# Feeding the second product of an MLP: six landing buffers instead of three, and an addition moved one phase earlier

### What is the reference?

```python
mod = silu(c) @ ada_w.T + ada_b          # shifts, scales and gates of attention and MLP
...
x = x + gate_msa[:, None, :] * o         # o: output of the attention
h2 = modulate(rmsnorm(x, g2, D), scale_mlp, shift_mlp)
m = gelu(h2 @ fc1_w.T + fc1_b, approximate=True) @ fc2_w.T + fc2_b
x = x + gate_mlp[:, None, :] * m
```

### Which lines change?

The fc2 phase gets six landing buffers in place of three, and `a_lo` is written into the landing buffer of its own load. A load goes out when TensorE has used the step that had the buffer six steps earlier. x1 plus gated bias is made in the fc1 phase by GpSimd, for one batch at a time, and stored to a new DRAM tensor that the fc2 phase loads; `bias` isn't loaded there any more. The loop runs over two pairs of batches. The tail of `lo` in fc1 becomes one full matmul of 128 rows per row tile instead of two matmuls of 64 rows on different rows, and each row tile reports by itself. Seven sums are stored and loaded, as before.

```diff
-        a_f = [... for i, o in enumerate((x_at, x_at + C_BYTES, tail_at))]
-        a_lo = [at(f"a_lo_{i}", [P, 7, T], F32R, o) for i, o in enumerate((h0_at[1], h_at[0], h_at[0] + 2 * C_BYTES))]
+        a_f, a_lo = zip(*[landed_at(f"a_lo_{i}", [P, 7, T], o) for i, o in enumerate(
+            (x_at, x_at + C_BYTES, tail_at, h0_at[1], h_at[0], h_at[0] + 2 * C_BYTES))])
...
+        def wait_used(eng, p, k):
+            if k < 0:
+                p, k = p - 1, k + MP
+            if k == MP - 1:
+                eng.wait_ge(prod_done, 7 * p + 7)
+            else:
+                eng.wait_ge(z_step, (MP - 1) * p + k + 1)
...
+            def store_row(b):
+                sp.wait_ge(biased, b + 1)
+                sp.dma_start(x1g_d[b], row[b % 2][:, :]).then_inc(row_out[b % 2], 16)
+            def load_row(b):
+                if b >= 2:
+                    sp.wait_ge(row_out[b % 2], 16 * (b // 2))
+                sp.dma_start(row[b % 2][:, :], x1_d[b]).then_inc(row_in[b % 2], 16)
+                sp.dma_start(bias[b % 2][:, :], gb2_d[b:b + 1, :].partition_broadcast(P)).then_inc(row_in[b % 2], 16)
...
                 for k in range(MP):
-                    if not (last and k + 3 >= MP):
-                        sp.wait_ge(a_split, MP * p + k + 1)
-                        load_a(p + (k + 3) // MP, (k + 3) % MP)
+                    if not (last and k + 6 >= MP):
+                        wait_used(sp, p, k)
+                        load_a(p + (k + 6) // MP, odd ^ ((k + 6) // MP), (k + 6) % MP)
...
                     passes += [(w_hi[:, t, k, :], lo[:, k, 0:count, :]) for k in range(KF)]
+                    passes += [(w_x[:, t, :], lo[:, KF, 0:count, :])]
                     for i, (w, a) in enumerate(passes):
-                        nc.tensor.matmul(dst, w, a, start=(i == 0), stop=False)
-                for t in range(2):
-                    rows = slice(t * TAIL, (t + 1) * TAIL)
-                    nc.tensor.matmul(acc[:, bank + t, 0:count * T], w_x[rows, t, :], lo[rows, KF, 0:count, :],
-                                     start=False, stop=True).then_inc(f_done, 1)
+                        ins = nc.tensor.matmul(dst, w, a, start=(i == 0), stop=(i == len(passes) - 1))
+                    ins.then_inc(f_done, 1)
```

More of the change, by code:

```diff
@@ L56 @@
 EARLY = 2
+SLOTS = 7
 EPS2 = 1e-24
@@ L67, in build @@
     x1_d = nc.dram_tensor("x_after_attention", [B, T, D], F32, kind="Internal").ap()
-    g_d = nc.dram_tensor("gelu_sums", [PAIRS, MP, P, 7 * T], F32, kind="Internal").ap()
+    x1g_d = nc.dram_tensor("x_after_attention_biased", [B, T, D], F32, kind="Internal").ap()
+    g_d = nc.dram_tensor("gelu_sums", [PAIRS, MP, P, SLOTS * T], F32, kind="Internal").ap()
     with ExitStack() as whole:
@@ L90, in build @@
                         h2_hi, h2_lo, early_pairs)
-        mlp_stage(nc, fc1_w, fc1_tail, fc1_bt, fc2_w, gate2_d, gb2_d, x1_d, g_d, out, coef, ident, minus_half,
+        mlp_stage(nc, fc1_w, fc1_tail, fc1_bt, fc2_w, gate2_d, gb2_d, x1_d, x1g_d, g_d, out, coef, ident, minus_half,
                   h2_hi, h2_lo, early_pairs, early_at, h2_at)
@@ L1144, in _, with mlp_stage @@
                 x1_of(B - 2, piece)
-def mlp_stage(nc, fc1_w, fc1_tail, fc1_bt, fc2_w, gate2_d, gb2_d, x1_d, g_d, out, coef, ident, minus_half,
+def mlp_stage(nc, fc1_w, fc1_tail, fc1_bt, fc2_w, gate2_d, gb2_d, x1_d, x1g_d, g_d, out, coef, ident, minus_half,
               h0_hi, h0_lo, early_pairs, early_at, h0_at):
@@ L1151, in mlp_stage @@
     STEPS = len(BLOCKS) * MP
+    SUMS = 4
     MADE = B - 2
@@ L1199, in mlp_stage @@
               for k, o in enumerate(w2_offsets)]
-        a_f = [at(f"a_f_{i}", [P, 7, T], F32, o) for i, o in enumerate((x_at, x_at + C_BYTES, tail_at))]
+        a_f, a_lo = zip(*[landed_at(f"a_lo_{i}", [P, 7, T], o) for i, o in enumerate(
+            (x_at, x_at + C_BYTES, tail_at, h0_at[1], h_at[0], h_at[0] + 2 * C_BYTES))])
         a_hi = [at(f"a_hi_{i}", [P, 7, T], F32R, o)
                 for i, o in enumerate((h0_at[0], h_at[1] + W2_BYTES, h_at[0] + C_BYTES))]
-        a_lo = [at(f"a_lo_{i}", [P, 7, T], F32R, o) for i, o in enumerate((h0_at[1], h_at[0], h_at[0] + 2 * C_BYTES))]
         c_at = h_at[0] + 3 * C_BYTES
@@ L1207, in mlp_stage @@
                           for i, name in enumerate(("p1", "u2", "u3", "u4")))
-        res, gate, bias = (at(name, [P, 2, D], F32, g_at + i * 2 * D * 4) for i, name in enumerate(("res", "gate", "bias")))
+        res, gate = (at(name, [P, 2, D], F32, g_at + i * 2 * D * 4) for i, name in enumerate(("res", "gate")))
+        row = [at(f"row_{i}", [P, D], F32, h0_at[0] + i * D * 4) for i in range(2)]
+        bias = [at(f"bias_{i}", [P, D], F32, h0_at[0] + (2 + i) * D * 4) for i in range(2)]
         acc = ctx.enter_context(nc.psum_tensor("acc", [P, 8, BANK], F32))
@@ L1239, in mlp_stage @@
         w2_split = sem("w2_split")
-        a_in = [sem(f"a_landed{i}") for i in range(3)]
+        a_in = [sem(f"a_landed{i}") for i in range(6)]
+        a_summed = sem("a_summed")
         a_hi_made = sem("a_hi_made")
@@ L1247, in mlp_stage @@
         gated = sem("mlp_gated")
-        biased = sem("mlp_biased")
         summed = sem("mlp_summed")
-        res_in = sem("res_landed")
-        gate_in = sem("gate_landed")
-        out_done = sem("out_done")
+        row_in = [sem(f"row_landed{i}") for i in range(2)]
+        biased = sem("row_biased")
+        row_out = [sem(f"row_out{i}") for i in range(2)]
+        rows_in = [sem(f"rows_landed{i}") for i in range(2)]
+        out_done = [sem(f"out_done{i}") for i in range(2)]
         def x_plan(blk):
@@ L1272, in h_of, with a_slot, a_loads @@
             return h_hi[i], h_lo[i], BLOCKS[blk][1]
+        ROW_STEPS = [(blk, n) for blk in range(2, LAST) for n in (0, 1, 3, 4, 6, 7)]
+        ROW_AT = {step: b for b, step in enumerate(ROW_STEPS) if b < B}
         def run_pairs(eng, pair):
[L1276 to L1289, removed]
+            pair(0, 0, 0, True, False)
+            with eng.Fori(0, PAIRS // 2 - 1) as two:
+                pair(2 * two + 1, two, 1, False, False)
+                pair(2 * two + 2, two + 1, 0, False, False)
+            pair(PAIRS - 1, PAIRS // 2 - 1, 1, False, True)
+        def wait_used(eng, p, k):
[5 more added lines that the diff above has]
+                eng.wait_ge(z_step, (MP - 1) * p + k + 1)
+        def a_slot(odd, k):
+            return (MP * odd + k) % 6
+        def a_loads(half, odd, k):
+            return 3 * half + (MP * odd + k) // 6 + 1
         block = ctx.enter_context(nc.Block())
@@ L1308, in load_w2, with load_a, load_rows @@
                              ).then_inc(w2_in[k], 16)
[L1310 to L1314, removed]
-                if not isinstance(p, int) or p >= 1:
[L1317 to L1324, removed]
+            def load_a(p, odd, k):
+                s = a_slot(odd, k)
+                sp.dma_start(a_f[s][:, 0:SLOTS, :].rearrange("p a b -> p (a b)"),
+                             g_d[bass.ds(p, 1), k, :, :].rearrange("a p s -> (a p) s")).then_inc(a_in[s], 16)
+            def store_row(b):
[6 more added lines that the diff above has]
+                sp.dma_start(bias[b % 2][:, :], gb2_d[b:b + 1, :].partition_broadcast(P)).then_inc(row_in[b % 2], 16)
+            def load_rows(p, i):
+                if not isinstance(p, int) or p >= 1:
+                    sp.wait_ge(out_done[i], 16 * p)
+                sp.dma_start(res[:, i, :], x1g_d[bass.ds(2 * p + i, 1), :, :].rearrange("a t d -> (a t) d")
+                             ).then_inc(rows_in[i], 16)
+                sp.dma_start(gate[:, i, :], gate2_d[bass.ds(2 * p + i, 1), :].partition_broadcast(P)
+                             ).then_inc(rows_in[i], 16)
             def store_out(p, i):
@@ L1328, in store_out @@
                 sp.dma_start(out[bass.ds(2 * p + i, 1), :, :].rearrange("a t d -> (a t) d"), res[:, i, :]
-                             ).then_inc(out_done, 16)
+                             ).then_inc(out_done[i], 16)
             for n in range(EARLY, MP):
@@ L1345, in _ @@
                         load_w2(k)
-                    if blk == LAST and n in (5, 6, 7):
-                        if n == 5:
+                    if blk == LAST and n in (3, 5, 6, 7):
+                        if n == 3:
                             sp.wait_ge(h_split, MADE)
-                        load_a(0, n - 5)
+                            sp.wait_ge(row_out[0], 8 * B)
+                            sp.wait_ge(row_out[1], 8 * B)
+                        load_a(0, 0, (3, 5, 6, 7).index(n))
+                    b = ROW_AT.get((blk, n), None)
+                    if b is not None:
+                        if b == 0:
+                            sp.wait_ge(f_done, 2 * MP)
+                        if b >= 1:
+                            store_row(b - 1)
+                        load_row(b)
+                    if (blk, n) == (LAST, 0):
+                        store_row(B - 1)
                     if blk == LAST and n == 8:
```

(84 more changed lines are left out.)

### Where does the old version spend its time?

The page is one execution under the profiler, slowest core; times in us unless marked ns, Lnnn a source line. Parts: engine busy times, 40 slices in busy tenths (PEclk is TensorE's granted clock), DMA queues, the critical chain, the costliest instruction groups (busy, mean ns, idle before and its releaser), DMA issues.

```text
span 1789.3 us, 35780 instructions
## 1 busy us (share of the span) xinstructions
PE 1710.4 (96%) x11672; PEld 1532.5 (86%) x11672; DVE 1124.8 (63%) x2655; ACT 953.2 (53%) x2165; POOL 503.8 (28%) x740
## 2 busy tenths in 40 slices
PE   6999999999999999997999999999997999999997
PEld 3799999999999999986987777777777998998987
DVE  5788888888888888885533443333455555555555
ACT  5777777777777777775644444343333333333332
POOL 2355565655555655550000000000000101011011
PEclk9999999999999999997999999999998999999999
DMA  9401111111111111115444544444475777777876
GB/s 280 122 28 53 53 53 53 51 35 46 53 53 53 53 53 53 46 41 180 155 145 147 180 165 163 164 148 159 171 225 188 239 235 225 243 236 233 244 229 202
DMA packets 101929, 243.91 MB, mean 136 GB/s; under 512 B 11104, under 2 KB 25708, under 8 KB 101872
## 3 DMA queue, kind: packets, MB, share of 16 engines
q1 hardware_dynamic: 101872, 243.16, 41.9%
HBM read 157.97 MB, written 85.16 MB: 136 GB/s over the span
## 4 chain that ended last, share of the span: by engine, by line
PE 33%; DMA 11%; SPq 3%; DVE 2%; ACT 2%; issue 2%; DVEq 0%; ACTq 0%
PE acc L1406 23%; DMA a_f<-gelu_sums 8%; PE acc L1449 7%; DMA out_dram<-res 3%; DVE a_lo L1611 2%; PE acc L1409 2%; ACT a_hi L1512 2%; PE acc L1391 1%; SPq L1323 1%; SPq L1319 1%; DMA gelu_sums<-g 1%; SPq L1321 1%; SPq L117 0%; SPq L1311 0%; ACT h L1473 0%
## 5 line engine op out<-in xcount | busy, mean ns | idle before, releaser
L1449 PE MATMUL acc<-w_hi,a_hi 128*128 128x288 f32 x1008 | 304.4, 302 | 38.9 <-DVE a_lo L1611 38.9
L1095 POOL TENSOR_TENSOR rpow<-ssg,minus_half 128x8 f32<-128x8 f32 x128 | 222.6, 1739 | 311.5 <-DVE ssg L1000 311.5
L1449 PE MATMUL acc<-w_lo,a_hi 128*128 128x288 f32 x1008 | 299.4, 297 | 0.0
L1449 PE MATMUL acc<-w_hi,a_lo 128*128 128x288 f32 x1008 | 299.3, 297 | 0.0
L1512 ACT ACTIVATE a_hi<-a_f 128x896 fp32r<-128x896 f32 x144 | 137.0, 952 | 259.7 <-DMA a_f<-gelu_sums 141.4
L1611 DVE TENSOR_TENSOR a_lo<-a_f,a_hi 128x896 fp32r<-128x896 f32 x144 | 156.9, 1090 | 176.5 <-ACT a_hi L1512 176.5
L1449 PEld LDWEIGHTS acc<-w_hi,a_hi 128*128 128x128 f32 x1008 | 192.6, 191 | 44.1 <-DVE a_lo L1611 29.6
L1503 ACT ACTIVATE g<-acc,fc_b 128x512 f32<-128x512 f32 (+1 forms) x162 | 95.0, 637 | 251.0 <-PE acc L1409 247.1
L737 ACT ACTIVATE pr<-ts_ps,neg_max 128x128 f32<-128x128 f32 x512 | 145.8, 367 | 95.5 <-DVE neg_max L955 95.4
L1449 PEld LDWEIGHTS acc<-w_lo,a_hi 128*128 128x128 f32 x1008 | 193.0, 192 | 0.0
L1449 PEld LDWEIGHTS acc<-w_hi,a_lo 128*128 128x128 f32 x1008 | 192.7, 191 | 0.0
(11 more groups left out here) (184 smaller groups left out, 3910.7 us busy)
## 6 DMA issues: line engine op xcount, KB each, us to landing
a_f<-gelu_sums SPq DMA_DIRECT2D x144, 448.0 KB, 4.6
gelu_sums<-g SPq DMA_DIRECT2D x63, 896.0 KB, 4.3
xin<-x_dram SPq DMA_DIRECT2D x32, 288.0 KB, 2.9
xres<-x_dram SPq DMA_DIRECT2D x32, 288.0 KB, 3.1
gate<-gate_msa_rows SPq DMA_DIRECT2D x32, 288.0 KB, 3.9
x_after_attention<-x SPq DMA_DIRECT2D x32, 288.0 KB, 2.1
res<-x_after_attention SPq DMA_DIRECT2D x32, 288.0 KB, 4.2
bias<-gated_fc_bias_rows SPq DMA_DIRECT2D x32, 288.0 KB, 5.4
```

Source lines behind the costliest of these rows:

```text
L1095: nc.gpsimd.tensor_tensor(rpow[:, :], ssg[:, :], minus_half[:, :], ALU.pow).then_inc(qk_pow, 1)
L1449: ins = nc.tensor.matmul(acc[:, bank, 0:NH], a[k % 3][:, s, :], w[:, s, :], start=(k == 0 and j == 0), stop=(k == MP - 1 and j == 2))
```

### How long did it take before?

| | before |
|---|---|
| time, median of 3 (lowest to highest) | 1795.42 us (1793.96 to 1795.93) |
| profiled execution: its time / its span | 1791.15 us / 1789.3 us |
| TensorE busy, share of the span | 1710.4 us, 96% |
| TensorE's waits for `a_lo` in the fc2 phase (line 1449) | 38.9 us in 16 waits, the longest 11.5 us |
| `a_hi` on ScalarE, `a_lo` on VectorE, 144 each | 952 ns and 1090 ns each |
| GpSimd's additions of x1 and gated bias, 32 | 1424 ns each, all in the fc2 phase |
| issue to landing: `a_f` / `bias` / `gelu_sums` | 4.6 / 5.4 / 4.3 us |
| last fc1 matmul of the span | ends at about 1330.4 us |

### Did it help?

The edit saved 3.2% of the run time.

| | before | after |
|---|---|---|
| time, median (lowest to highest) | 1795.16 us (1793.96 to 1795.93) | 1738.66 us (1733.19 to 1741.12) |
| ratio, 95% interval | | 0.9682 (0.9658 to 0.9705) |
| span of the profiled execution | 1789.3 us | 1736.3 us |
| first fc1 matmul to first fc2 matmul | 829.95 to 1330.27: 500.3 us | 832.78 to 1321.42: 488.6 us |
| first fc2 matmul to the end | 459.0 us | 414.9 us |

The change takes 56.5 us off. In the profiled executions it is 53.0 us: 44.1 in fc2, 11.7 in fc1, and the attention stage, which the change doesn't touch, came 2.8 us later at the start of fc1.

A forecast was written before the change was run, and what follows sets the result against it. The prediction took TensorE to set the end in both changed phases, starving for loads in fc2. Gains of 42.5 and 8 us, less 4 and 2.5, rounded to about 45, gave 1750 us, range 1738 to 1765.

The forecast's parts named there:

- Direction and size in fc2: fc2: TensorE's waits for loads go; 42.5 us gained behind the first pair, 8 in it, less 4 for short waits left.
- the pairs behind the first: fc2, 15 pairs of 189 matmuls: 15 ns less for each of 2835 matmuls, 42.5 us gained.
- 8 for the first: fc2, first pair: earlier loads, not held by the last store, leave 2 or 3 of 11.5 us, a gain of 8.
- waits that stay: fc2, boundaries of pairs: short waits are left there, 4 us taken back from the gain.
- The mechanism in fc2: fc2: loads wait for `a_lo` of three steps earlier; issued five steps ahead, about 14 us, each pair's wait should go.
- Moved bias: fc2: a pair needs about 5.9 MB instead of 6.5, 240 GB/s in 24.6 us, under the 300 seen.
- Tails: fc1: a step goes from 6.12 plus 0.43 us to 6.59 us, a cost of 2.5 us with the small blocks.
- The way it might have ended slower: fc1: row transfers delay `gelu_sums` stores, 1 us in each of 63 steps; fc2 gains only 40; about 1820 us, chance 0.04.
- rounding: Whole kernel: the summed gain, less rounding for doubt, was put at about 45 us.

### Why was the prediction right, and where it was wrong?

**The main cause.** The change made the kernel faster, 1795.16 to 1738.66 us, above all because TensorE no longer waits once in each pair of batches of fc2 for one late load: the waits behind the first pair went from 26.3 us, some 1.9 us in each of 14, to none. The late load is one of the loads of sums. SyncE can only issue it after it has waited for the store of the second output and has issued the six row loads of the next pair (x1, bias and gate of two batches) in one lump. In the kernel before, in the lines below from SyncE's queue and ScalarE, it went out at 1613.87 us, its `a_hi` began at 1621.99, and TensorE, ready at 1622.38, waited 1.84 us until its `a_lo` was made. The load ahead of the lump went out at 1608.03 for a step that TensorE began at about 1619.6 (an estimate, from 1622.38 and the 2.77 us that 21 matmuls take).

```profile
1605.91 0.35 SPq L1328 DMA_DIRECT2D out_dram<-res  x1
1608.03 0.33 SPq L1311 DMA_DIRECT2D a_f<-gelu_sums  x1
1610.77 0.33 SPq L1319 DMA_DIRECT2D res<-x_after_attention  x1
...
1613.24 0.38 SPq L1323 DMA_DIRECT2D gate<-gate_mlp_rows  x1
1613.87 14.13 SPq L1311 DMA_DIRECT2D a_f<-gelu_sums  x6
...
1621.99 2.03 ACT L1512 ACTIVATE a_hi<-a_f 128x896 fp32r<-128x896 f32 x2 [6.24 <-DMA a_f<-gelu_sums]
```

Two parts of the change each end this wait alone. Loads released by TensorE's use go out some 2 to 3 us earlier than loads released by the split. Taken back alone, with the six landing buffers kept and the row loads in one lump as before, this release cost 34 us (1743.80 to 1777.96 us), and 26.8 us of waits returned, as many as the kernel before has. And the row loads alone cut into two halves, on the kernel before, with its three buffers and its release, took 34 us off (1799.45 to 1765.45 us) and left no wait for `a_lo` behind the first pair.

**Direction and size in fc2: right.** The prediction gave 42.5 us for the pairs behind the first and 8 for the first, less 4 for waits that stay, 46.5 in all; measured were 44.1 us from the first fc2 matmul to the end. The terms were off by a little and made up for each other, which is luck. The matmul settled at 132.2 ns instead of 129.9, taken from too short a stretch, and no waits were left at the boundaries of pairs. The first pair's longest wait went from 11.5 to 4.1 us, where 2 or 3 were forecast; what is left hangs on the last pieces of fc2's weights, which the prediction didn't count. The first pair's waits were 4.8 to 5.2 us in the three traces with the new start of fc2, one of them with release by the split, and 10.0 to 13.3 us in the five with the old start. So this gain goes with the loads sent earlier and the six buffers that take them; no run parts those two.

Of the 44.1 us, 34.1 are waits (38.9 to 4.8). Most of the rest is busy time: a matmul took 135.1 ns of it before between 1400 and 1700 us and takes 132.2 now, 8.8 us in 3024. In those windows before, the granted clock was 0.98, 0.98 and 1.00, and from 1345 to 1355 us, behind the longest wait, 0.50, the lower of the two levels (1.2 GHz); after, it is 1.00 in all three. The clock can't be all of it: in the third of these stretches it was already 1.00, and a matmul took 133.5 ns (94.50 us for 708). What makes the 8.8 us beyond the clock stays open, but they go with the waits and not with the buffers: with three buffers and the rows moved and halved, it was 2269 matmuls in the same 300 us, 132.2 ns each, without a wait.

**The mechanism in fc2: half right.** The prediction said that the load could only be issued when the split of three steps earlier was made, and that going out five steps ahead, 14 us, would end the wait. That the release matters is shown. That three landing buffers were too few is not: three landing and three split buffers had been nearly as deep as six in place, since an undisturbed load went out 11.6 us ahead of its use (1608.03 to about 1619.6), and with them kept the halved row loads were enough. What was missed is which load came late, the one behind the store and the six row loads, 8.5 us ahead of its use. The size came out all the same, because it was taken from the rate of a stretch without waits, which any cure of the wait brings. The trace of before had the right path, as a chain of store, row loads, load of sums, split. The Trainium skill says in "DMA: Bandwidth & Descriptors", section "Anatomy of one DMA — SWDGE (gpsimd) path", that a wait for a semaphore happens on the issuing sequencer and not in the DMA engines; the section is on transfers that GpSimd issues. The trace of before agrees for SyncE: it issues a load at 1608.03 us, and the next thing, the first row load, at 1610.77, just when the store sent at 1605.91 has landed (4.70 us in the chain of waits).

**Moved bias: little by itself.** The prediction counted its bytes as room, not as gain. With everything else of the change kept and the rows put back in one lump, fc2 has as few waits (0.7 us behind the first pair), and the time is 0.970 of before instead of 0.968. So the release and the new order of the row loads don't add: either alone ends the waits.

**Tails: wrong, the step that failed.** The prediction took 0.43 us for the two half tails against 2 x 0.235 for full ones and charged 2.5 us. fc1 got 11.7 us shorter instead, and with the full tails alone the kernel took 1786.25 us against 1799.45. The figure of 0.235 was the mean of the 26 other matmuls of the step, and it already held the half tails' cost to their neighbours. By starts a full matmul takes 0.226 us, while the two half tails add 0.09 us before them and 0.12 behind them to their own 0.43. A step went from 6.55 to 6.34 us. The Trainium skill says in "TensorEngine Tiling (Array Packing)", section "Key Properties", that a change of tiling mode drains TensorE; the traces fit it, with 0.21 us for a change there and back, but don't show that a drain is what takes it.

**The way it might have ended slower: not seen.** The prediction feared that the row loads and stores would hold back fc1 by 1 us a step. The moved rows raised the DMA share in fc1 from 0.45 to 0.74 (1000 to 1100 us), but TensorE was busy for the whole of those 100 us in both kernels. Row loads and stores in SyncE's list didn't hold it back: with the rows moved and the half tails kept, fc1 took 459.3 us from its second block to the first fc2 matmul, as before.

The time fell at the lower end of the range. The terms of the prediction add up to 44.0 us, which it rounded up to 45; the profiled executions differ by 53.0. The 8.0 us between are the tails (2.5 + 11.7), less the 2.4 that fc2 fell short, the 2.8 by which fc1 began later and the 1.0 of rounding. So the wrong sign of the tails is most of the miss.

### What carries over to other kernels?

Where an engine waits once in each turn of a loop and not at each step, find the one late transfer and lay its whole path out against a time that the waiting engine sets: wait for the store, issues, landing, conversion. Here 2 to 3 us on that path were enough, and a cheap cure (row loads in halves, 34 us) stood beside a dear one (new buffers and release). Count a matmul by the distance of starts, with its neighbours on both sides, before two small ones are put side by side to save one full one.

### What did the runs show that was not expected?

Two concurrent matmuls of 64 rows and 512 columns cost 0.64 us of TensorE with what they add to their neighbours, two full ones 0.45: packing the rows lost time here. In the kernel after, TensorE is busy for all of 100 us in fc2 and its weight loads for 99.83, while the DMA share is 0.76 to 0.77; behind the first pair no wait is left that more buffers or fewer bytes could take away.
